# Side columns of a convolution as four 64x64 tiles in place of eight 64x32 tiles

**Profile.** How to read it: one execution, slowest core, us unless ns; L and a number is a source line. 1 busy time by engine, 2 the same in 40 slices (tenths; PEclk the granted TensorE clock), 3 DMA queues, 4 the chain that set the end, 5 groups by cost and what they waited for, 6 DMA issues and landing times.

```text
span 1100.6 us, 43918 instructions
## 1 busy us (share of the span) xinstructions
PE 1040.6 (95%) x20052; PEld 547.4 (50%) x20052; DVE 595.7 (54%) x632; ACT 458.9 (42%) x895; POOL 162.8 (15%) x312
## 2 busy tenths in 40 slices
PE   5899999899999999999999998999999999999985
PEld 3555555545555554655555445434343343466653
DVE  4687888655556666555556565201223223367754
ACT  2356655233344444134444442233444444465525
POOL 2022222011111111011111110112103012121100
PEclk8999999999999999999999999999999999999999
DMA  9299889488889888489888897578757363100000
GB/s 323 50 218 212 205 187 247 125 244 257 250 260 267 245 244 236 134 257 268 259 263 249 249 232 178 137 174 196 176 135 183 89 158 88 33 7 1 2 2 20
DMA packets 66984, 194.16 MB, mean 176 GB/s; under 512 B 22288, under 2 KB 24848, under 8 KB 59536
## 3 DMA queue, kind: packets, MB, share of 16 engines
q1 hardware_dynamic: 54512, 138.38, 47.0%
q0 software_dynamic: 12288, 52.97, 17.7%
HBM read 138.32 MB, written 52.95 MB: 174 GB/s over the span
## 4 chain that ended last, share of the span: by engine, by line
PE 86%; DVE 7%; issue 4%; ACT 2%; DMA 0%; DVEq 0%; ACTq 0%
PE psum L685 16%; PE psum L671 15%; PE psum L717 12%; PE psum L699 7%; PE psum L644 6%; PE psum L656 5%; PE psum L590 5%; PE psum L578 4%; PE psum L630 2%; PE psum L733 2%; PE psum L741 1%; DVE wspec L1428 1%; PE psum L931 1%; DVE xt L1331 1%; PE psum L781 1%
## 5 line engine op out<-in xcount | busy, mean ns | idle before, releaser
L1143 ACT ACTIVATE x_now<-psum,conv_bias 128x512 f32<-128x512 f32 x256 | 156.9, 688 | 367.6 <-PE psum L699 283.1
L1360 DVE STREAM_TRANSPOSE vt<-psum 128x1024 f32<-128x1024 f32 x64 | 125.3, 1957 | 182.0 <-PE psum L644 182.0
L1331 DVE STREAM_TRANSPOSE xt<-x_now 128x1024 f32<-128x1024 f32 x100 | 199.2, 2029 | 14.6 <-ACT x_now L1143 8.3
L1337 DVE STREAM_TRANSPOSE ft<-psum 128x1024 f32<-128x1024 f32 x50 | 99.8, 1996 | 178.3 <-PE psum L578 178.3
L685 PE MATMUL psum<-halo,conv 64*32 64x512 f32 x3072 | 188.9, 593 | 4.1 <-issue 3.8
L671 PE MATMUL psum<-halo,conv 128*128 128x512 f32 x384 | 182.0, 609 | 0.7 <-ACT x_now L1143 0.7
L515 POOL DMA_DIRECT2D activations<-x_now x192 | 94.4, 492 | 587.6 <-PE psum L685 391.2
L355 ACT ACTIVATE spec<-psum 32x128 f32<-32x128 f32 x372 | 143.7, 386 | 70.7 <-PE psum L590 66.9
L717 PEld LDWEIGHTS psum<-dft,vt 64*64 64x64 f32 x8192 | 130.6, 135 | 73.9 <-issue 72.6
L717 PE MATMUL psum<-dft,vt 64*64 64x64 f32 x8192 | 145.5, 221 | 2.5 <-issue 2.5
L671 PEld LDWEIGHTS psum<-halo,conv 128*128 128x128 f32 x384 | 67.3, 188 | 87.3 <-issue 79.7
(11 more groups left out here) (172 smaller groups left out, 799.2 us busy)
## 6 DMA issues: line engine op xcount, KB each, us to landing
halo<-activations SPq DMA_DIRECT2D x768, 132.0 KB, 3.5
activations<-x_now POOLq DMA_DIRECT2D x192, 264.0 KB, 4.1
wspec<-in_spec SPq DMA_DIRECT2D x64, 256.0 KB, 5.0
xcol<-in_xcol SPq DMA_DIRECT2D x16, 384.0 KB, 5.3
x_now<-in_ser SPq DMA_DIRECT2D x2, 1024.0 KB, 6.6
spec<-in_onehot SPq DMA_DIRECT2D x8, 256.0 KB, 5.7
wspec<-in_causal SPq DMA_DIRECT2D x8, 256.0 KB, 5.9
tower_out<-ft POOLq DMA_DIRECT2D x64, 8.0 KB, 3.6
```

Of the source, the lines that this page charges most:

```text
L1143: copy(x_now[:, k, 16 * u:16 * u + 16, 0:G], acc[u].rearrange("p (i j) -> p i j", j=G), ACT.Prelu, bias=conv_bias[:, l:l + 1], alpha=SLOPE ...
L1331: vec.transpose(xt[:, 32 * m:32 * m + 32, :], src).then_inc(s_xt, 1)
L1360: vec.transpose(vt[:, k].rearrange("p h r o -> p (h r) o").rearrange("p y o -> p o y"), backed.rearrange("p a b -> p (a b)").rearrange("p ...
```

**Old kernel.**

| | before |
|---|---|
| median of 3 runs | 1098.75 us (1096.44 to 1103.43) |
| the profiled execution: time, span | 1102.35 us, 1100.6 us |
| TensorE matmul busy | 1040.6 us, 95% of the span |
| TensorE weight load busy | 547.4 us, 50% |
| VectorE, ScalarE, GpSimd busy | 595.7, 458.9, 162.8 us |
| chain that ended last, TensorE | 86% of the span |
| of it at line 685, 671, 717, 699, 644 | 16%, 15%, 12%, 7%, 6% |
| DMA, mean | 176 GB/s |

**Computes.**

```python
h = concat([grid, x]) @ P_w + P_b               # 32 channels
for i in range(4):
    h_ft = rfft2(h)
    out_modes = einsum("bixy,ioxy->boxy", h_ft[:, :, :16, :16], w_c[i])
    spec = irfft2(out_modes, s=(64, 64))
    conv = conv3x3(h, conv_w[i], "SAME") + conv_b[i]
    h = leaky(spec + conv)
out = leaky(h @ Q1_w + Q1_b) @ Q2_w + Q2_b
h = out + attention(layernorm(out))
h = h + feed_forward(layernorm(h))
```

**Change tried.** The eight products of a call, each of 64 inputs and 32 outputs, become four of 64 inputs and 64 outputs: both output groups of one phase column are made by one product. The weights of the second column are laid out in the other order, so that the outputs fall where they belong. The end of the side columns of the first pair of a layer now signals a semaphore, on which the inverse x step of that pair waits.

```diff
@@ -113,7 +113,7 @@
         conv = sb("conv", [128, NL - 1, 512])
         centre = [conv[:, l, 0:256].rearrange("p (a n) -> p a n", a=2) for l in range(NL - 1)]
         edge_y = [conv[:, l, 256:320].rearrange("p (a n) -> p a n", a=2) for l in range(NL - 1)]
-        edge_x = [conv[:, l, 320:448].rearrange("p (v a n) -> p v a n", v=2, a=2) for l in range(NL - 1)]
+        edge_x = [conv[:, l, 320:448].rearrange("p (h a n) -> p h a n", h=2, a=2) for l in range(NL - 1)]
         corner = [conv[:, l, 448:512].rearrange("p (a n) -> p a n", a=2) for l in range(NL - 1)]
         fold_w = sb("fold_w", [128, 4, 128])
         fold_p = sb("fold_p", [128, 4, 96])
@@ -157,6 +157,7 @@
         s_mode = sem("s_mode")
         s_free = [sem("s_free0"), sem("s_free1")]
         s_seg = sem("s_seg")
+        s_sides = sem("s_sides")
         s_half = sem("s_half")
         s_acc = sem("s_acc")
         s_x = sem("s_x")
@@ -691,22 +692,25 @@
                 l, p = place(T)
                 pe.wait_ge(s_seg, 2 * (T - PAIRS) + 2)
                 pe.wait_ge(s_side[T % 2], halo_loads(T))
-                for r in range(2):
-                    for f in range(2):
-                        for h in range(2):
-                            s, u = 1 - f ^ h, v + 2 * h
-                            g = 32 * (2 * s + (r ^ h))
-                            z = mm(acc[u][g:g + 32, :], edge_x[l - 1][64 * f:64 * f + 64, h, r, :],
-                                   window(T, 1, f, u, 0, -1 if s == 0 else 1), start=False, stop=p > 0,
-                                   skip_group_check=True)
-                            if p > 0 and r == 1 and f == 1:
-                                z.then_inc(s_acc, 1)
+                for f in range(2):
+                    for h in range(2):
+                        s, u = 1 - f ^ h, v + 2 * h
+                        z = mm(acc[u][64 * s:64 * s + 64, :],
+                               edge_x[l - 1][64 * f:64 * f + 64, h, :, :].rearrange("p a n -> p (a n)"),
+                               window(T, 1, f, u, 0, -1 if s == 0 else 1), start=False, stop=p > 0,
+                               skip_group_check=True)
+                        if p > 0 and f == 1:
+                            z.then_inc(s_acc, 1)
+                if p == 0:
+                    z.then_inc(s_sides, 1)
 
             def spectral(T, part):
 
                 k, ends = T % 2, T < PAIRS or T % PAIRS == 0
                 if part == 0:
                     pe.wait_ge(s_vt, T + 1)
+                    if T >= PAIRS and T % PAIRS == 0:
+                        pe.wait_ge(s_sides, 2 * (T // PAIRS))
                 if part >= 2:
                     pe.wait_ge(s_half, 2 * T + part - 1)
                 for ih in range(4):
@@ -1775,7 +1779,7 @@
                     centre[a, b, :, :, 0, s, r] = tap(a - r, b - s)
                     centre[a, b, :, :, 1, s, 1 - r] = tap(a - r, b - s)
                 edge_x[b, a, :, :, 0, r] = tap(a - r, 1 - 2 * b)
-                edge_x[1 - b, 1 - a, :, :, 1, r] = tap(a - r, 1 - 2 * b)
+                edge_x[1 - b, 1 - a, :, :, 1, 1 - r] = tap(a - r, 1 - 2 * b)
             for s in range(2):
                 edge_y[a, b, :, :, s] = tap(1 - 2 * a, b - s)
                 if b != s:
```

**Outcome.** The edit hardly moved the run time (+0.32%).

The kernel with the change takes 1102.09 us (median of 16 runs), the kernel before 1098.89 us (16 runs beside them): ratio 1.0032, 95% interval 1.0016 to 1.0048. The change costs 3.2 us. The profiled execution after has a span of 1104.3 us, against 1100.6 us.

What follows compares the result with a forecast made beforehand. TensorE was taken to bound the kernel; forward step 0.86 + 0.13 and side columns 1.73 sum to 2.72 us as before, with perhaps 2 us won in the last layer and at boundaries: 1097 us, range 1088 to 1105.

Steps and rivals of the forecast that it cites:

- Half the products, not half the time: Side columns: half the records go, but time only falls from 1.86 to 1.73 us, 0.13 being the tiling's end.
- The end moves and isn't saved: Forward rows step: the 0.13 us tiling end moves there from behind the side columns; both steps sum to 2.72 us as before.
- About 2 us to win in the last layer and at the layer boundaries: Some last-layer pairs and three layer boundaries: a tiling end can go, perhaps 20 times 0.13 us, 2 us in all.
- Four large tiles fill less well: Side columns: 16 records cost 2.06 us, 48 pairs lose 0.2 us each, kernel 1108 us; chance of slower 0.07.
- Products follow each other without idle time, and only their time counts: Second and third layers: a pair takes about 14.1 us, nothing else ends a wait, so only TensorE time counts.

**Why the prediction was wrong.**

The prediction was 1097 us, almost no change with a small gain; measured were 1102.09 us for 1098.89, a loss of 0.32% that is clear of the noise, though inside the range that was given.

**Half the products, not half the time: right.** It was said that four 64x64 tiles with 16 records need as long as eight 64x32 tiles with 32, but for the end at a change of tiling. The side columns were to go from 1.86 to 1.73 us and went to 1.78.

**The end moves and isn't saved: right.** It was sized at 0.13 us and put on the forward rows step: that went from 0.86 to 0.99 us. With the inverse y step, the three steps take 3.74 us for 3.75, and an undelayed pair 13.94 us in both kernels. The Trainium skill, "TensorEngine Tiling (Array Packing)", section "Key Properties", says that a change of tiling mode drains TensorE; this trace agrees, with those 0.13 us.

**About 2 us to win in the last layer and at the layer boundaries: the size fits by luck.** It was 20 times 0.13 us, which is 2.6 us and not 2. It was said that something is won where the side columns come right behind the row products and at the boundaries, and nothing after a front step. In the last layer the side columns and the inverse y step went from 2.91 to 2.74 us in the five pairs behind row products, and from 2.90 to 2.74 us in nine pairs after a front step too; that is 2.3 us in 14 pairs. At the boundaries nothing was won: the inverse y step waits there for VectorE and starts 2.36 us after the side columns, against 2.29 before. The gain of the last layer was less than the pairs of the second and third layers lost.

**Four large tiles fill less well (given as the strongest way to a slower time): it did not happen.** It priced the side columns at 2.06 us; they take 1.78. The kernel became slower in a way that was not among those given.

**Products follow each other without idle time, and only their time counts: this step failed.** Already before, an undelayed pair took 13.94 us while the 28 steady pairs of the second and third layers took 14.08 on average; the 14.1 us of the prediction was a mean with delays in it, and was taken for the time of the products. What was missing is TensorE's instruction stream, and it is the main cause of the loss. The stream comes in blocks of 256 instructions (its queue moved 152 packets of 16,384 bytes, 64 bytes an instruction), and TensorE pauses where a block has not landed in time. With the change the 28 pairs lose 9.2 us to such delays, where they lost 4.0 us before.

The inverse x step alone uses 256 instructions in 2.0 us. Where a block begins 49 to 96 instructions after that step began, the load of the next block began 0.9 to 1.8 us after the block's own first instruction and took 0.9 to 1.7 us, and TensorE went on 1.24 to 1.61 us after it had landed. By then the block was used up: all 24 pairs with such a block, in the traces of the two kernels and of three more runs, lost 0.53 to 2.03 us. Blocks that begin 16 to 42 instructions after the step's start are used up still faster, but there the load of the next had begun 0.4 to 1.6 us ahead of the block's first instruction, and 20 of 24 such pairs lost nothing. With 598 instructions a pair the kernel before came back to nearly the same three places every three pairs (18 to 40, 104 to 126 and 188 to 210), and none lies in the costly stretch, though the second is at its edge. The change takes 32 instructions from a pair, and the places wander through the stretch: six pairs of the 28 fall into it and lose 6.4 us.

That the place of the blocks is the main cause, and not the tiling, three runs show. Twelve tiny products put once into the kernel before, at a place where TensorE waits, moved the blocks by 48 instructions: 1105.96 us for 1099.66, with tiles and steps untouched. The change with its side products cut in two of 256 columns each, so that a pair has 598 instructions again, took 1098.65 us against the same 1099.66. The two edits together took 1104.22 us. In the traces of the change and of these runs, all 15 pauses over 0.56 us in the 28 pairs end at the same instruction of a block, 256 n + 193, and 1.24 to 1.61 us after a block landed. The change's own gain on the products isn't clear of the noise: with the old number of instructions its ratio is 0.9983, with an interval of 0.9961 to 1.0005.

The clock isn't the cause. In the profiled execution of the change TensorE ran at the lower of its two levels (a granted clock of 0.50 to 0.51) in two short stretches more than in that of the kernel before, which cost 2.8 us there, but both lie outside the 28 pairs. Over all runs the mean granted clock was 0.991 with the change (16 runs) and 0.991 before (29 runs), and 0.993 with the twelve tiny products, the slowest of all.

Three things are not settled. A pause costs a pair more than its own length (one of 0.37 us after the change made a pair 0.82 us longer). In such pairs some tiles begin the forward rows step while others still work at the rows, as if tiles had come out of step until the next change of tiling; that was only read from the order of records. Why a load begins early for some blocks and late for others isn't shown. And the last layer, whose pauses fell from 11.3 to 8.3 us in the profiled executions, was not tried by itself; each kernel has one profiled execution.

**What to carry to other kernels.**

A change that takes instructions away also moves all that come after them against the blocks in which they are fetched. Where a step uses up hundreds of short instructions in two microseconds, this can cost or give half a per cent (1105.96 us for 1099.66 here), more than the change itself; so compare undelayed repetitions of a stage first, and then count what the delayed ones have in common. Before a small loss is put down to an edit, shift the old kernel's stream by a few dozen instructions at a place where the engine waits anyway, and see how far its time moves by that alone.

**What the runs showed of the hardware.**

A load of 256 instructions (16,384 bytes) for TensorE took 1.1 to 1.2 us in its queue (medians of the five traces). From the second layer on it began 1.3 to 1.4 us after the first instruction of the block ahead of it (medians), and no block's first instruction started sooner than 1.24 us after its landing. The Trainium skill, "Runtime: NRT & Kernel Launch", section "Instruction fetch mechanics", says that instructions are refilled in blocks of 16 KiB, 256 instructions, and that crossing a boundary is mostly hidden. The packets agree with the size. The second part held in most pairs, 96 of 140 with 0.04 us lost on average; where it did not, TensorE paused at a boundary for up to 1.58 us in the 28 pairs and 2.25 us in the last layer, and the measurement decides.

Each product in the kernel's code puts two products and two weight loads into this stream: cutting the 8 side products of a pair in two took the pair from 566 to 598 instructions, four for each.
